# Multiplying fp32 exponentials with fp32 values in the last unit of each attention

### Which function is being tuned?

```python
scores = jnp.einsum('bhqd,bhkd->bhqk', q, k) / math.sqrt(Dh)
scores = scores + _alibi_slopes(H)[None, :, None, None] * rel[None, None]
scores = jnp.where(causal[None, None], jnp.float32(-1000000000.0), scores)
attn = jax.nn.softmax(scores, axis=-1)
out = jnp.einsum('bhqk,bhkd->bhqd', attn, v)
out = out.transpose(0, 2, 1, 3).reshape(B, S, D)
return out @ out_w.T + out_b
```

### Which lines change?

Units 5 and 11 no longer have two float16 parts. ScalarE writes only the fp32 exponentials, nobody subtracts, and TensorE multiplies `pt` in fp32 by `vf`, an fp32 copy of the values of the second key tile and the second half of the heads: one fp32 matmul of 9 columns for each head where there were three float16 ones. ScalarE makes `vf` once for each sequence, 64 columns, just ahead of its copy of the values into `va`. GpSimd sets the columns of ones in `vf` at the start. Before, VectorE made the subtraction of units 5 and 11.

```diff
+        vf = sb("vf", [P, NSEQ, 8 * (AD + 1)])
...
-        DVE_PLO = [2, 5, 11]
+        DVE_PLO = [2]
+        EXACT = [5, 11]
...
         def wait_phi(eng, n):
 
-            if n in DVE_PHI:
+            if n in EXACT:
+                pair_wait(eng, n // NU, f"second{n % NU}", 1)
+            elif n in DVE_PHI:
...
         def wait_plo(eng, n):
 
-            if n in DVE_PLO:
+            if n in EXACT:
+                eng.wait_ge(S["pv_done"], n + 1)
+            elif n in DVE_PLO:
                 eng.wait_ge(S["plo_dve"], DVE_PLO.index(n) + 1)
             elif n >= 0:
-                eng.wait_ge(S["plo_pool"], sum(k not in DVE_PLO for k in range(n + 1)))
+                eng.wait_ge(S["plo_pool"], sum(k not in DVE_PLO + EXACT for k in range(n + 1)))
...
+            fills.append((vf[:, :, :].rearrange("p q (h e) -> p q h e", e=AD + 1)[:, :, :, AD:AD + 1], 1.0))
...
-                    if n in DVE_PLO:
+                    if n in DVE_PLO + EXACT:
                         continue
...
+                exact = misc_of(("values", q))[:, SEQ - 8 * AD:SEQ].rearrange("p (h e) -> p h e", e=AD)
+                act.activation(vf[:, q, :].rearrange("p (h e) -> p h e", e=AD + 1)[:, :, 0:AD], exact, ACT.Copy, scale=1.0 / WSCALE).then_inc(S["vf_copied"], 1)
                 act.activation(dst, src, ACT.Copy, scale=1.0 / WSCALE).then_inc(S["v_copied"], 1)
...
-                        if n in DVE_PHI:
+                        if n in DVE_PHI + EXACT:
                             act.activation(pt[:, n % PTRING, :], src, ACT.Exp, scale=AD ** -0.5).then_inc(pair_sem(q, name), 1)
...
                     wait_phi(pe, n)
-                    wait_plo(pe, n)
+                    if n in EXACT:
+                        pe.wait_ge(S["vf_copied"], q + 1)
+                    else:
+                        wait_plo(pe, n)
...
+                        if n in EXACT:
+                            ins = nc.tensor.matmul(o, pt[:, n % PTRING, hh * P:(hh + 1) * P], vf[:, q, hh * w:(hh + 1) * w], start=False, stop=True,
+                                                   skip_group_check=True)
+                            continue
                         pw = [part[:, n % PRING, hh * P:(hh + 1) * P] for part in (phi, plo)]
                         for m, (p, r) in enumerate(PASSES):
```

More of the change, by code:

```diff
@@ L264, in build @@
         ROWS = ("r_var_ready", "r_rstd_ready", "r_shift_ready", "r_xn_ready", "r_xnT_ready", "r_xhi_ready")
-        ATTN = ("qk_ready", "roped", "qk_summed", "part_hi", "query_low", "keys_copied", "spread_ready", "v_ready", "v_copied", "s1_ready", "negmax",
+        ATTN = ("qk_ready", "roped", "qk_summed", "part_hi", "query_low", "keys_copied", "spread_ready", "v_ready", "v_copied", "vf_copied", "s1_ready", "negmax",
                 "pad_zeroed", "mT_ready", "s2_ready", "phi_dve", "plo_pool", "plo_dve", "pv_done", "oTa_ready", "ya_ready",
@@ L575, in wait_gate_bank @@
                 eng.wait_ge(S["e_act_ready"], g)
-        FILLS = 11 + 2 * NSEQ
+        FILLS = 12 + 2 * NSEQ
         scratch = sb("scratch", [P, 1])
         def wait_phi(eng, n):
-            if n in DVE_PHI:
+            if n in EXACT:
+                pair_wait(eng, n // NU, f"second{n % NU}", 1)
+            elif n in DVE_PHI:
                 eng.wait_ge(S["phi_dve"], DVE_PHI.index(n) + 1)
```

### What does the profiler show before the change?

The page is one execution under the profiler, slowest core; times in us unless marked ns, Lnnn a source line. Parts: engine busy times, 40 slices in busy tenths (PEclk is TensorE's granted clock), DMA queues, the critical chain, the costliest instruction groups (busy, mean ns, idle before and its releaser), DMA issues.

```text
span 235.3 us, 6414 instructions; the slowest of 8 cores (231.6 to 235.3 us)
## 1 busy us (share of the span) xinstructions
PE 221.0 (94%) x2483; PEld 173.0 (74%) x2483; DVE 180.5 (77%) x546; ACT 149.5 (64%) x260; POOL 136.9 (58%) x148
## 2 busy tenths in 40 slices
PE   6498999999999989999999999999999999999994
PEld 2145777887877767869999899765785587889993
DVE  1386958788758898887867877888879959776965
ACT  3334555998859987366565664387941799848451
POOL 3022664377697749789757554137912199945742
PEclk9979999999999999999999999999999999999998
DMA  5998919600000004000000000000000000000000
GB/s 132 276 350 241 175 34 324 271 0 4 0 4 0 3 0 169 12 0 4 1 3 3 0 4 0 3 0 3 3 3 0 3 4 1 3 3 0 25 0 25
DMA packets 7037, 12.28 MB, mean 52 GB/s; under 512 B 2272, under 2 KB 5088, under 8 KB 6496
## 3 DMA queue, kind: packets, MB, share of 16 engines
q1 hardware_dynamic: 6144, 10.48, 14.8%
q10 hardware_dynamic: 864, 1.40, 2.3%
HBM read 11.61 MB, written 0.26 MB: 50 GB/s over the span
## 4 chain that ended last, share of the span: by engine, by line
PE 64%; DVE 14%; POOL 8%; issue 5%; ACT 4%; DMA 3%; SPq 0%; DVEq 0%; ACTq 0%
PE set L1479 23%; PE bO L1535 12%; DMA ident<-ident_dram 3%; POOL work_mem L709 3%; PE set L1574 3%; POOL seq_mem L774 3%; PE set L1407 3%; DVE work_mem L1150 2%; PE set L1666 2%; PE set L1622 2%; PE set L1514 2%; PE set L1662 2%; PE set L1424 2%; PE set L1633 2%; PE set L1687 1%
## 5 line engine op out<-in xcount | busy, mean ns | idle before, releaser
L709 POOL TENSOR_TENSOR work_mem<-work_mem 128x512 f16<-128x512 f32 (+1 forms) x59 | 66.9, 1150 | 42.6 <-ACT work_mem L868 42.4
L859 ACT ACTIVATE work_mem<-set 128x512 f32<-128x512 f32 (+1 forms) x60 | 34.7, 578 | 25.9 <-PE set L1479 22.1
L1150 DVE TENSOR_TENSOR work_mem<-work_mem,set 128x512 f32<-128x512 f32 (+1 forms) x53 | 35.4, 670 | 16.5 <-PE set L1479 13.5
L868 ACT ACTIVATE work_mem<-work_mem 128x512 f16<-128x512 f32 (+1 forms) x60 | 35.9, 612 | 16.3 <-DVE work_mem L1150 8.7
L774 POOL TENSOR_TENSOR seq_mem<-work_mem,seq_mem 128x1024 f16<-128x1024 f32 x9 | 19.1, 2131 | 10.2 <-ACT seq_mem L953 9.7
L1535 PE MATMUL bO<-w2F1hi,work_mem 128*128 128x128 f16 x248 | 24.0, 219 | 0.7 <-POOL work_mem L709 0.7
L677 POOL TENSOR_TENSOR rstd<-vpe,neghalf 128x2 f32<-128x2 f32 x12 | 8.5, 706 | 17.6 <-DVE vpe L1038 17.6
L1535 PEld LDWEIGHTS bO<-w2F1hi,work_mem 128*128 128x128 f16 x248 | 17.1, 98 | 2.1 <-POOL work_mem L709 1.0
L1211 DVE SCALAR_TENSOR_TENSOR x<-bO,rgate,x 128x128 f32<-128x128 f32 x56 | 16.9, 344 | 1.8 <-PE bO L1535 1.3
L1169 DVE TENSOR_TENSOR work_mem<-work_mem,set 128x512 f32<-128x512 f32 (+1 forms) x24 | 15.3, 639 | 3.3 <-PE set L1514 3.0
L836 ACT ACTIVATE xn<-x,shift,rstd 128x128 f32<-128x128 f32 x24 | 10.5, 485 | 9.0 <-DVE shift L1052 8.9
(11 more groups left out here) (277 smaller groups left out, 598.2 us busy)
## 6 DMA issues: line engine op xcount, KB each, us to landing
conv_mem<-convw_dram SPq DMA_DIRECT2D x1, 2304.0 KB, 16.6
stage_mem<-w1g_dram SPq DMA_DIRECT2D x1, 1152.0 KB, 7.3
stage_mem<-w1u_dram SPq DMA_DIRECT2D x1, 1152.0 KB, 11.3
stage_mem<-w_dram SPq DMA_DIRECT2D x1, 1152.0 KB, 13.6
conv_mem<-spreadm_dram SPq DMA_DIRECT2D x1, 512.0 KB, 3.4
stage_mem<-w1g_dram SPq DMA_DIRECT2D x1, 448.0 KB, 9.8
stage_mem<-w_dram ACTq DMA_DIRECT2D x1, 448.0 KB, 11.0
stage_mem<-w1u_dram SPq DMA_DIRECT2D x1, 448.0 KB, 11.6
```

The lines of the kernel that those rows point to most:

```text
L709: pool.tensor_tensor(ehh[1][:, g % HHDEEP, 0:w], eh[:, g % HDEEP, 0:w], ehh[0][:, g % HHDEEP, 0:w], ALU.subtract)\
L859: act.activation(eact[:, g % 2, 0:st.width], gate_of(g)[:, 0:st.width], func, scale=scale).then_inc(S["e_act_ready"], 1)
L868: act.activation(ehh[0][:, g % HHDEEP, 0:w], eh[:, g % HDEEP, 0:w], ACT.Copy).then_inc(S["e_hhi_ready"], 1)
L1150: return dve.tensor_tensor(dst, act_of(g), up, ALU.mult)
```

### How long did it take before?

| | |
|---|---|
| time, median of 3 runs | 235.41 us (235.06 to 235.43) |
| the profiled execution: time, span of its slowest core | 237.22 us, 235.3 us |
| spans of the 8 cores | 231.6 to 235.3 us |
| busy share: TensorE, its weight loads, VectorE, ScalarE, GpSimd | 94%, 74%, 77%, 64%, 58% |
| chain that ended last, by engine | PE 64%, DVE 14%, POOL 8%, issue 5%, ACT 4%, DMA 3% |

### What was predicted before the run?

The prediction took TensorE's fixed order, nearly without a gap around 158 us and from 173 to 204 us, as the bound; +0.15 (copies) + 0.6 (products) - 0.44 (relief) = +0.3 us, so 235.7 us, range 234.6 to 236.9.

### Did it help?

The kernel now needs 1.2% more time.

The changed kernel takes 237.62 us (median of 4 runs, 236.96 to 239.35) against 235.24 us for the kernel before beside it: 2.4 us slower by the medians; the ratio is 1.0122, interval 1.0088 to 1.0156, which is 2.9 us. Measured once more, in a later set of runs, the ratio was 1.0083 (1.0061 to 1.0105), 2.0 us slower. The microseconds given for the experiments are worked out from the ratios in the same way. Times, ratios and counts of cores leave out the few executions in which the cores of one die ran at a much lower granted clock than the others.

The account below looks back on a forecast made before the run.

Parts of the forecast that it names:

- eight fp32 matmuls at 0.11 to 0.12 us each, +0.3 us a unit: TensorE, units 5 and 11: eight fp32 matmuls take about 0.9 us against 0.6 us for 24 float16 ones, +0.6 in all.
- The outer case of the prediction: TensorE, units 5 and 11: each fp32 matmul costs its whole 0.19 us weight load, giving 236.8 us; slower side 0.34.
- The copies of the values: ScalarE near 158 us: 64 more values copied ahead of an eviction TensorE awaits, +0.15 us; second copy falls into idle time.
- The relief: One exponential and one subtraction fewer per unit: at 201 us TensorE's GpSimd wait ends, -0.44 us; at 172 us nothing.
- The way to the faster side: Near 200 us: relieved ScalarE, VectorE and GpSimd shorten the chain from residual to last row transposes, 234.7 us; faster side 0.29.

### Why was the prediction wrong?

**The main cause.** Units 5 and 11 are the last pieces of the attention's second product for the two sequences. The eight fp32 matmuls of such a unit take 1.70 to 1.76 us of TensorE, where the 24 float16 matmuls took 0.61 us, and TensorE runs its fixed order there with almost no idle time. That is +2.24 us for the two units, where the prediction counted +0.6. I measure it on the stretch of TensorE's order from the first transposes of the attention's maxima (near 150 us) to the last transposes of rows (near 210 us). With the fp32 product alone, the work of the other engines left as it was, this stretch grew from 58.46 to 60.81 us at full clock. With the relief alone, which is the work taken off ScalarE and VectorE with the product in float16, it shrank to 57.96 us and the kernel was 0.9 us faster. The changed kernel has both, 60.21 us: +2.24 for the product, +0.12 for new copies, -0.61 for the relief make +1.75 us. The prediction was 235.7 us, 234.6 to 236.9, and the kernel took 237.62 us.

**The step that failed: eight fp32 matmuls at 0.11 to 0.12 us each, +0.3 us a unit.** The pace was read rightly and applied to the wrong thing. It was divided out of rows of the trace (8 rows in 1.13 us, 2 rows in 0.36 us), and 0.106 to 0.110 us is just what a row of the new product takes on average. But an fp32 matmul of the source is two rows, each a weight load of its own and a matmul. The trace of before showed it: the product with `w3g` has 2 x 2 matmuls for each sequence in the source and stands as x8 in its row, and the row with `dd,tri`, x2, is one matmul of the source. Counting source matmuls, the first says 0.24 us each. With two rows of 0.11 to 0.12 us for each of eight matmuls a unit takes 1.8 to 1.9 us, and the sum would have been +0.15 + 2 x (1.8 to 1.9 - 0.6) - 0.44 = +2.1 to +2.3 us, 237.5 to 237.7 us, and forecast slower. The outer case of the prediction, the whole 0.19 us weight load for each matmul, was too cheap for the same reason: one source matmul takes 0.21 to 0.22 us, its two overlapping loads more than one load's full duration. By the prediction's own terms that case also adds up to 237.0 us (+0.15 + 2 x (1.52 - 0.6) - 0.44) and not to the 236.8 us that it gives.

**Why a narrow product is priced so.** In fp32 the moving columns don't set the price: the rows with 9 columns start 0.112 us apart, and those with 128 columns in the kernel before do too. (The first two rows of a unit are closer, 0.03 us in unit 5 and 0.08 in unit 11, so 16 take 1.70 and 1.76 us.) Both have a weight load of 128 columns; that the load sets the pace fits this, but no run varied it. In float16 a load with its matmul passes each 25 ns at 9 columns ((0.75 - 0.17) / 23), three of them 76 ns; one fp32 matmul, 0.21 to 0.22 us, costs 2.8 to 2.9 times as much. In the Trainium skill, TensorE: Matmul & The Clock Gate, "LDWEIGHTS (loading the stationary operand)", a weight load takes its number of columns over 1.2 GHz, an estimate of 107 ns for 128 columns, and "Weight-path perf modes — Fast Weight Load (FWL) and DoubleRow" says that the fast load is on only where the type is not FP32. The trace fits both: 112 ns from one fp32 pair to the next, 25 ns for float16. That page's measured gain of the fast load is about 2 times; here the pairs differ by about 4.5 times, and the measurement decides.

**The copies of the values, forecast +0.15 us: nearly right.** The 64-column copy of the first sequence took 0.22 us and moved the float16 exponential behind it, for whose end TensorE waited 0.28 instead of 0.16 us. The stretch up to unit 5 grew by 0.12 us in every kernel that had the copies. The second copy was hidden.

**The relief, forecast -0.44 us at unit 11 and nothing at unit 5: right in place, a little small.** With the change in unit 5 alone the stretch was 59.67 us, 58.46 + 0.12 + 1.09, so the exponential and the subtraction that left there returned nothing. At unit 11 they were worth 0.61 us. The idle time of 0.44 us that the trace names for TensorE's wait for GpSimd is counted from the modelled end of the matmul before it; from start to start that matmul came 0.82 us after its predecessor instead of 0.22 us, 0.60 us late. GpSimd's subtraction of 128x512 elements just ahead of it went from 2.11 us to 1.16 us once VectorE's subtraction no longer ran beside it; the forecast of about 1 us was right. The traces leave little room for the exponential that left ScalarE at the same time: on core 0 that GpSimd operation starts 48.48 us behind the start of the stretch before and 49.70 us in the changed kernel, 48.49 without the 1.21 us that the copy and unit 5 add, so it didn't start earlier, it only ran shorter; and ScalarE was busy beside it in both.

**The way to the faster side, that relieved engines shorten the chain behind unit 11, did not happen.** From the end of unit 11 to the last row transposes it is 6.93 us before and 6.94 us after at full clock.

**What the sum had no term for: the clock.** In the profiled execution of the changed kernel two of eight cores went to 0.50 of the clock for 3.38 us right behind the fp32 run of unit 11 and lost 1.6 us, and the time is that of the slowest core. It is an addition that comes and goes, not the cause: in the other three executions of that set, and in all six of a later set, no core had a mean clock of 0.994 or less, and the later set was still 2.0 us slower than before. That is 0.25 us more than the 1.75 us of the stretch, which is also what the median over all cores gained there; this rest on the slowest core was not taken apart. With the fp32 product in unit 11 alone 16 of 80 cores had such a low mean clock, with the product but not the relief 16 of 32, with it in unit 5 alone 0 of 64, with the relief alone 0 of 40. What decides whether a core falls stays open: the kernel with the product of unit 11 in three parts was to show it, but it ran where the unsplit one had no falls either, and one core of the kernel before ran at 0.50 for 3.41 us near 12 us of its span, far ahead of the attention.

### What carries over to other kernels?

Before pricing a matmul from a row of the trace, divide the row's count by the number of matmuls in the source: an fp32 one here is two rows. At 9 moving columns three float16 passes (76 ns) beat one fp32 matmul (0.21 to 0.22 us), and work taken off other engines is worth only the waits that it ends, here 0.61 us. A kernel whose precision allows one float16 exponential in place of two parts would get that relief without the fp32 product; here the kernel that did so left out the low part and no longer computed the reference.

### What did the runs show of the hardware?

- An fp32 matmul of 128x128 by 9 columns is two load and matmul pairs, 0.112 us apart, as they are with 128 columns; a weight load row of 0.192 us overlaps the next one. An fp32 transpose is one row: two in the source stand as x2.
- The granted clock can fall to 0.50 behind a 1.76 us run of such matmuls, although TensorE has no gap before or after: 3.38 us of it cost 1.6 us. In two traced executions it began within 1 us behind the run, on 2 and on 5 of 8 cores. In the later set of the changed kernel no core of 48 had a mean clock of 0.994 or less.
- A GpSimd subtraction of 128x512 took 2.11 us while VectorE subtracted 128x1024 beside it and 1.16 us without, ScalarE being busy in both.
